# Second attention: norm applied ahead of the maximum, softmax in two halves, gate's product ahead of the out-projection, row stores ahead of the next loads

## The chip, the cores and the metric

The kernel runs on one core of one Trainium2 chip. The metric is device time in microseconds, from launch to end; the profile's span is from the first to the last instruction of one execution. A core has TensorE (PE, with its weight loads as PEld), VectorE (DVE), ScalarE (ACT), GpSimd (POOL) and SyncE (SP, which here only starts DMA transfers). Each engine runs its own list of instructions in order; semaphores tie the lists together.

## What is computed

A small vision tower on 64 images of 36 patches: patch embedding with two norms, an attention, a gated three-branch causal attention, a second attention with relative positions, and a top-1 mixture of four experts, each behind a layer norm and added to the residual `h`. The change lies in the second attention and in the gate behind it:

```python
q, k, v = (shape_heads(x @ W + b) for W, b in ((Wq, bq), (Wk, bk), (Wv, bv)))     # x: 64 x 36 x 192, 12 heads of 16
scores = einsum('bhid,bhjd->bhij', q, k) + einsum('bhid,ijhd->bhij', q, pos_k) + einsum('ijhd,bhjd->bhij', pos_q, k)
attn = softmax(scores / sqrt(D * 3.0), axis=-1)
out = einsum('bhij,bhjd->bhid', attn, v).transpose(0, 2, 1, 3).reshape(Bx, Sx, EMB) @ Wo + bo
h = h + out
x = layernorm(h)                                    # feeds the experts
expert = argmax(softmax(x @ gate_w + gate_b - gate_center))
```

## The kernel before

Three images are one tile of 108 rows, two tiles one pair; there are 11 pairs (`NP`). The program goes through four stages: embedding, first attention and gated attention in one software pipeline over the pairs; the relative terms (PE L819 to L868), which SP stores to a scratch in HBM; the second attention, again a software pipeline over the pairs; and the sort and the experts.

In the second attention one step handles three pairs at once: `a` (its scores and softmax), `b = a - 1` (its values and out-projection) and `c = a - 2` (its norm and gate). There is no planner; the order of each engine's list is written by hand, in a function `step1` for each engine. The first steps and the last are written out, those between are a loop.

- PE (`step1`, L870): scores of `a` into banks 4 and 5 (`scores`, L538, 36 matmuls); transposes of the probabilities of `b` (`turn`, L553, into banks 0, 1 and 6); value projection of the next pair, first tile (`front_v`, L532); value products of `b` (`values`, L564); second tile of the projection; transposes of the normed rows of `c` (`transpose_norm`, L522, into bank 6); out-projection of `b` (`project_out`, L579, bank 7); gate's product of `c` (L911 to L914, bank 1). `keep_clock` (L659) issues filler matmuls whose result nobody reads.
- DVE (`step1`, L1396): `bias_scores(a)` adds the relative terms to the scores (L1347, L1349) and ends with `centre` (L1054), which takes the maximum of each of the 24 groups (L1057) and subtracts it (L1059); `norm_apply(4, c)` (L1033, once a tile); `probabilities(a)` with the row sum (L1065), the reciprocal (L1067) and the product into `pp` (L1071); `add_residual(b)` (L1040) with the norm's statistics (L1022, L1026); `gate_scores(c)` (L1356).
- ACT (`step1`, L1798): copies of the transposed probabilities (L1579), spreading of the next queries into `qz` (`spread_q1`), copy of the values (`copy_values`, L1585), exponentials of `a` (L1574), copy of the transposed norm (`copy_norm`, L1547), copy and spreading of v (L1555, L1562).
- POOL: for each pair the norm's power (`power(4, i)`, L1852 and L1854), then `spread_k1(i + 3)`, which waits for the scores of the pair before and writes the masked keys (L2002 and L2005, products of two SBUF tensors into SBUF).
- SP (loop at L437): loads of the relative terms (`load_terms`, L405), of the next pair's norm (`load_norm`, L396), store of v (`store_v`, L337), the two row stores of pair `i - 3` (`store_rows`, L417 for `h`, L421 for the normed rows; the second waits for `norm_apply` of that pair), a part of the experts' weights (`load_experts`, L427), load of v (`load_v`, L346).

`norm_apply(4, c)` writes both tiles into `xn_b`, waits until the rows of the pair before have been stored, and its rows are what `transpose_norm(4, c)` on PE waits for. In the first attention the same `norm_apply` runs for other norms (into `xn_a` and `xn_b`), and POOL computes that stage's gate with small instructions (L1903 among them).

## Time and profile before

| | us |
|---|---|
| device time, median of 3 runs (lowest to highest) | 656.45 (650.96 to 660.94) |
| the profiled execution's own device time | 653.9 |
| its span, first to last instruction | 652.1 |
| busy in the span: PE, DVE, ACT, POOL | 585.2, 412.3, 256.5, 266.5 |
| chain that ended last: share of PE, DVE, issue, POOL | 38%, 19%, 17%, 13% |
| mean granted TensorE clock of the span | 0.954 |

How to read it: TensorE is busy for nine tenths of the span, but its matmul records are pipelined, so busy is not the same as at its peak, and fillers count as busy. The granted clock is 1.00 at 2.4 GHz and 0.50 at 1.2 GHz. The chain of waits is followed back from the last instruction, at each step to what released it. "Issue" in it is time for which the profile shows no wait. Of the kernel's stages, the second attention takes 390.6 to 518.8 us of the span.

### The profile page before, as it was taken

Reading aid. Unit: us, or ns where it says so; the run is one execution under the profiler, and the core shown is the slowest. Engines: PE = TensorE matmul, PEld = TensorE weight load, DVE = VectorE, ACT = ScalarE, POOL = GpSimd, SP = SyncE. Lnnn points to the kernel's source line nnn. Section 1 sums busy time; section 2 is a strip of 40 time slices with the busy share of each in tenths; the row PEclk is TensorE's granted clock in tenths of the full one; section 3 lists DMA queues with packets and bytes.
Section 4 is the critical chain, followed back from the end, with each engine's and each line's share of the span. In section 5 each row is a group of like instructions: output and inputs, shape, how many; then the busy total and the mean of one; then the engine's idle time right before and its main releaser. Section 6 shows DMA issues by size and latency. Waiting matters only on the chain.

```text
span 652.1 us, 19076 instructions
## 1 busy us (share of the span) xinstructions
PE 585.2 (90%) x7088; PEld 517.5 (79%) x7089; DVE 412.3 (63%) x883; ACT 256.5 (39%) x690; POOL 266.5 (41%) x461
## 2 busy tenths in 40 slices
PE   7879899999999999999999886898998759999994
PEld 6768788888888888887777775687887539999993
DVE  4457677777778787776753592868888372443431
ACT  2244554555545455642533301545556202112210
POOL 3122553727346372643552001424422126766762
PEclk9889999999999999998899977979999869999998
DMA  7401202011110111000000064347766101112110
GB/s 253 179 21 42 64 12 63 16 56 41 41 61 10 61 33 49 21 11 21 12 1 22 4 211 142 99 142 205 213 183 177 42 9 45 50 54 60 55 42 12
DMA packets 27352, 46.23 MB, mean 71 GB/s; under 512 B 4070, under 2 KB 21278, under 8 KB 27182
## 3 DMA queue, kind: packets, MB, share of 16 engines
q1 hardware_dynamic: 23854, 36.70, 18.9%
q0 software_dynamic: 3024, 5.32, 2.8%
q10 hardware_dynamic: 432, 3.63, 1.5%
q8 instruction: 30, 0.49, 0.3%
q14 instruction: 12, 0.10, 0.0%
HBM read 31.22 MB, written 15.29 MB: 71 GB/s over the span
## 4 chain that ended last, share of the span: by engine, by line
PE 38%; DVE 19%; issue 17%; POOL 13%; DVEq 3%; ACT 1%; DMA 1%; POOLq 1%; SPq 0%; ACTq 0%
PE ps L549 8%; PE ps L964 6%; PE ps L460 4%; PE ps L978 4%; DVE col L1057 3%; DVEq L1513 2%; PE ps L506 2%; PE ps L528 2%; DVE xn_b L1033 2%; PE ps L827 2%; DVE big L1332 2%; DVE col L1065 2%; POOL col L1863 2%; PE ps L662 2%; DVE sc_a L1130 1%
## 5 line engine op out<-in xcount | busy, mean ns | idle before, releaser
L1852 POOL TENSOR_SCALAR col<-col 108x2 f32<-108x2 f32 x44 | 10.9, 248 | 147.0 <-DVE col L1026 144.8
L964 PE MATMUL ps<-kT_all,big 96*128 96x128 f32 x504 | 60.5, 276 | 1.7 <-DVE big L1496 1.7
L964 PEld LDWEIGHTS ps<-kT_all,big 96*128 96x128 f32 x504 | 57.9, 190 | 3.7 <-DVE big L1496 3.7
L1832 ACT ACTIVATE big<-ps 128x384 f32<-128x384 f32 x42 | 20.6, 491 | 99.7 <-PE ps L964 99.7
L549 PE MATMUL ps<-kblk,qz 64*108 64x144 f32 x792 | 58.5, 302 | 1.3 <-POOL kblk L2005 1.3
L549 PEld LDWEIGHTS ps<-kblk,qz 64*108 64x108 f32 x792 | 53.4, 182 | 4.1 <-issue 2.6
L506 PE MATMUL ps<-tokc,xg 128*108 128x192 f32 x264 | 48.1, 327 | 1.0 <-DVE xg L1086 1.0
L978 PE MATMUL ps<-big 128*128 x252 | 44.3, 326 | 0.0
L506 PEld LDWEIGHTS ps<-tokc,xg 128*108 128x108 f32 x264 | 42.4, 173 | 1.5 <-DMA tokc<-tok_in 1.1
L460 PE MATMUL ps<-wc,xnT_a 97*108 97x192 f32 (+1 forms) x176 | 37.1, 346 | 6.3 <-DMA xnT_a<-rel_scratch 6.3
L1579 ACT ACTIVATE pTa<-ps 100x432 f32<-100x432 f32 x66 | 30.2, 531 | 31.5 <-PE ps L559 31.5
L1574 ACT ACTIVATE pr_a<-sc_a 108x864 f32<-108x864 f32 x22 | 20.3, 924 | 56.6 <-DVE sc_a L1059 56.5
L2002 POOL TENSOR_TENSOR kblk<-kT_all,head_mask 128x864 f32<-128x864 f32 x11 | 17.9, 1627 | 57.7 <-PE ps L549 52.6
L978 PEld LDWEIGHTS ps<-big 128*128 128x128 f32 x252 | 40.5, 190 | 0.0
L460 PE MATMUL ps<-wc,oT 97*108 97x192 f32 (+1 forms) x176 | 35.0, 343 | 1.1 <-ACT oT L1585 1.1
L1859 POOL TENSOR_TENSOR col<-col,mhalf 108x1 f32<-108x1 f32 x22 | 12.2, 555 | 55.8 <-DVE col L1093 50.0
L460 PEld LDWEIGHTS ps<-wc,xnT_a 97*108 97x108 f32 (+1 forms) x176 | 27.9, 178 | 8.6 <-issue 6.5
L2023 POOL DMA_INDIRECT kT_all<-xn_rows,ids x21 | 27.0, 1288 | 18.6 <-issue 16.8
L2039 POOL DMA_INDIRECT out<-kT_all,ids x21 | 23.6, 1126 | 25.4 <-DVE kT_all L1510 20.4
L1854 POOL TENSOR_TENSOR col<-col,mhalf 108x2 f32<-108x2 f32 x44 | 31.6, 719 | 3.7
L662 PE MATMUL ps<-tokc 128*128 128x432 f32 x64 | 30.9, 611 | 1.2 <-DVE sc L1356 1.2
L460 PEld LDWEIGHTS ps<-wc,oT 97*108 97x108 f32 (+1 forms) x176 | 29.0, 181 | 3.0 <-issue 2.5
(228 smaller groups left out, 1397.5 us busy)
## 6 DMA issues: line engine op xcount, KB each, us to landing
x_sb<-x_in SPq DMA_DIRECT2D x22, 324.0 KB, 3.1
big<-moe_in SPq DMA_DIRECT2D x8, 672.0 KB, 6.2
wc<-w_in ACTq DMA_DIRECT2D x1, 2833.5 KB, 9.7
rel_scratch<-big SPq DMA_DIRECT2D x6, 445.5 KB
xg<-rel_scratch SPq DMA_DIRECT2D x11, 243.0 KB
rel_scratch<-big SPq DMA_DIRECT2D x11, 162.0 KB
big<-rel_scratch SPq DMA_DIRECT2D x11, 162.0 KB
rel_scratch<-xnT_c SPq DMA_DIRECT2D x11, 162.0 KB, 2.0
```

Source lines behind the costliest of these rows:

```text
L460: last = nc.tensor.matmul(dst, lhs[0:rows, c, :], weights[0:rows, c, :], start=(c == 0), stop=(c == 1))
L506: nc.tensor.matmul(bk(u)[0:TT, 0:C], xg[:, u, k * TT:(k + 1) * TT], wt[:, k, :], start=(k == 0), stop=(k == KF - 1))
L549: last = nc.tensor.matmul(dst, q[rows, i0:i0 + TT], k[rows, :, j0:j0 + NTOK], start=(b == 0), stop=(b == GI - 1))
L662: nc.tensor.matmul(bk(n)[:, 0:432], ident, tokw("wt")[:, 0:432], start=True, stop=True)
L964: last = nc.tensor.matmul(bank(u, m // 3)[:, m % 3 * TM:(m % 3 + 1) * TM], w1_now[0:HC + c, u, c, m * 128:(m + 1) * 128], mxT[0:HC + c, u, ...
L978: last = nc.tensor.matmul(bank(u, 3)[:, 0:C], hidT[:, u, m * TM:(m + 1) * TM], w2[:, bass.ds(e, 1), m, :].rearrange("p e n -> p (e n)"), s ...
L1574: A.activation(pr_a[:], sc_a[:], ACT.Exp, scale=scale).then_inc(sem["exped"], 1)
L1579: A.activation(pTa[:, 4 * n:4 * n + 4, :], bk(banks[n])[0:SLOT, 0:4 * TT].rearrange("p (k t) -> p k t", k=4), ACT.Copy)\
L1832: A.activation(hidT[:, u, half * 3 * TM:(half + 1) * 3 * TM], bank(u, half)[:, 0:3 * TM], ACT.Gelu).then_inc(sem["hid_ready"], 1)
L1854: G.tensor_tensor(pair_cols(c0 + 12), pair_cols(c0 + 11), mhalf[0:TT].unsqueeze(2), ALU.pow)\
L2023: return G.indirect_dma_start(dst[:, k % 2, :], None, rows[:, :], bass.IndirectOffsetOnAxis(ap=ids[:, k:k + 1], axis=0), bounds_check=NT_T ...
L2039: G.indirect_dma_start(out[:, :], bass.IndirectOffsetOnAxis(ap=ids[:, k:k + 1], axis=0), my[:, k % 2, :], None, bounds_check=NT_TOK - 1, o ...
```

## The change

In DVE's `step1` the maximum and the subtraction leave `bias_scores` and come behind `norm_apply`; subtraction, exponentials and row sum are made in two halves of 432 columns (one tile of the pair each), with semaphores of their own (`row_max1`, `centred1`, `exped1`, `row_sum1`); the product into `pp` stays whole. On PE, `transpose_norm` moves ahead of `values`, and the gate's product ahead of `project_out`; the transposes go to bank 3 in place of 6; the scores of pair 0 and the value projections of pairs 0 and 1 stand ahead of the steps; fillers change in number and place. On ACT, the copy of the transposed norm moves ahead of the copy of the values in the full steps. On SP, the row stores move ahead of the next norm's load. POOL's list is unchanged. Left out of the diff is only the list of semaphore names.

```diff
@@ -274,7 +274,7 @@
         norm_at = {0: 16, 1: 64, 2: 64, 4: 64}
         norm_out = {0: xn_a, 1: xn_b, 2: xn_b, 4: xn_b}
         norm_outT = {0: xnT_a, 1: xnT_b, 2: xnT_c, 4: xnT_b}
-        norm_bank = {0: 2, 1: 7, 2: 6, 4: 6}
+        norm_bank = {0: 2, 1: 7, 2: 6, 4: 3}
         V0, V1 = 2, 2
         TURN0, TURN_LAST, TURN1, TURN1_LAST = (6, 7, 2), (6, 5, 2), (0, 1, 6), (0, 4, 6)
         rel_flat = rel2.rearrange("t p x -> (t p x)")
@@ -436,14 +436,14 @@
                 load_v(i, 1)
             with sp.Fori(3, NP - 1) as i:
                 load_terms(i)
+                store_rows(i - 3)
                 load_norm(i + 1)
                 store_v(i, 1)
-                store_rows(i - 3)
                 load_experts(i - 3)
                 load_v(i, 1)
             load_terms(NP - 1)
+            store_rows(NP - 4)
             store_v(NP - 1, 1)
-            store_rows(NP - 4)
             load_experts(NP - 4)
             load_v(NP - 1, 1)
             store_rows(NP - 3)
@@ -867,56 +867,66 @@
                 high_terms(4 * ((g + 1) % 2), qT_high, pk_pairs, g)
             pe.wait_ge(sem["rel_dve"], 18)
 
+            def gate_product(c):
+
+                pe.wait_ge(xnT_s[4], c + 1)
+                for u in range(2):
+                    last = project_tokens(bk(1)[0:TT, u * NE:(u + 1) * NE], xnT_b[:, u], slab("gate"))
+                last.then_inc(sem["gate_ps"], 1)
+
             def step1(a, b, c, n=None, idle=0):
 
                 if a is not None:
                     if b is not None:
                         pe.wait_ge(sem["biased2"], a)
                     scores(NP + a)
-                    keep_clock(1, idle)
+                    keep_clock(3, idle)
                 if b is not None:
-                    if c is not None:
-                        pe.wait_ge(xnT_s[4], c)
                     if a is None:
                         pe.wait_ge(sem["biased2"], NP)
                     elif c is not None:
                         pe.wait_ge(sem["choice_step"], c)
                     turn(NP + b, TURN1 if a is not None else TURN1_LAST)
-                    if a is None:
-                        keep_clock(2, 1)
                 if n is not None:
                     pe.wait_ge(sem["load_xnT"], n * 16 + 16)
                     pe.wait_ge(sem["v_copied"], NP + n)
                     front_v(slab("v1"), V1, (0,))
-                elif a is not None:
-                    keep_clock(3, 1)
+                elif b is not None:
+                    pe.wait_ge(sem["v_copied"], 2 * NP)
+                    keep_clock(V1, 1)
+                if c is not None:
+                    pe.wait_ge(xnT_s[4], c)
+                    if a is not None:
+                        transpose_norm(4, c)
                 if b is not None:
                     pe.wait_ge(sem["vblk_ready"], NP + b + 1)
                     pe.wait_ge(sem["pT_ready"], 3 * (NP + b) + 3)
                     values(NP + b, 0)
                 if n is not None:
                     front_v(slab("v1"), V1, (1,))
-                if c is not None and b is not None:
-                    transpose_norm(4, c)
                 if c is not None:
+                    if a is not None:
+                        gate_product(c)
+                    else:
+                        if b is None:
+                            keep_clock(V1, 3)
+                        transpose_norm(4, c)
                     pe.wait_ge(sem["h3"], c + 1)
-                    pe.wait_ge(sem["choice_step"], c)
                 if b is not None:
                     project_out(NP + b, slab("o1"), 7)
-                if c is not None:
+                if c is not None and a is None:
                     if b is None:
-                        keep_clock(2, 3)
-                        transpose_norm(4, c)
-                        keep_clock(2, 1)
-                    pe.wait_ge(xnT_s[4], c + 1)
-                    for u in range(2):
-                        last = project_tokens(bk(1)[0:TT, u * NE:(u + 1) * NE], xnT_b[:, u], slab("gate"))
-                    last.then_inc(sem["gate_ps"], 1)
-
+                        keep_clock(V1, 1)
+                    pe.wait_ge(sem["choice_step"], c)
+                    gate_product(c)
+
+            step1(0, None, None)
             pe.wait_ge(sem["load_xnT"], 16)
             front_v(slab("v1"), V1)
-            step1(0, None, None, 1)
-            step1(1, 0, None, 2, 4)
+            pe.wait_ge(sem["load_xnT"], 32)
+            pe.wait_ge(sem["v_copied"], NP + 1)
+            front_v(slab("v1"), V1)
+            step1(1, 0, None, 2, 2)
             step1(2, 1, 0, 3)
             with pe.Fori(1, NP - 3) as i:
                 step1(i + 2, i + 1, i, i + 3)
@@ -1348,7 +1358,31 @@
                                 rel_t[:, :, 0:288].rearrange("p u (s x) -> p s u x", s=2), ALU.add)
                 V.tensor_tensor(by_side[:, :, 2], scored[:, :, 2], rel_t[:, :, 288:432], ALU.add)\
                     .then_inc(sem["biased2"], 1)
-                centre(NP + i, sem["biased2"], i + 1)
+
+            halves = [slice(s * H * NTOK, (s + 1) * H * NTOK) for s in range(2)]
+
+            def centre1(i):
+                dve.wait_ge(sem["biased2"], i + 1)
+                V.tensor_reduce(row_max, all_scores, AX, ALU.max).then_inc(sem["row_max1"], 1)
+                dve.wait_ge(sem["row_max1"], i + 1)
+                for s in range(2):
+                    part = sc_a[:, halves[s]].rearrange("p (g j) -> p g j", j=NTOK)
+                    V.tensor_tensor(part, part, row_max[:, s * H:(s + 1) * H].unsqueeze(2).broadcast_to([TT, H, NTOK]),
+                                    ALU.subtract).then_inc(sem["centred1"], 1)
+
+            def probabilities1(i):
+                for s in range(2):
+                    dve.wait_ge(sem["exped1"], 2 * i + 1 + s)
+                    V.tensor_reduce(row_sum[:, s * H:(s + 1) * H],
+                                    pr_a[:, halves[s]].rearrange("p (g j) -> p g j", j=NTOK), AX, ALU.add)\
+                        .then_inc(sem["row_sum1"], 1)
+                dve.wait_ge(sem["row_sum1"], 3 * i + 2)
+                V.reciprocal(row_sum, row_sum).then_inc(sem["row_sum1"], 1)
+                dve.wait_ge(sem["row_sum1"], 3 * i + 3)
+                V.tensor_tensor(pp[:].rearrange("p (g x) -> p g x", x=64)[:, :, 0:NTOK],
+                                pr_a[:].rearrange("p (g j) -> p g j", j=NTOK),
+                                row_sum.unsqueeze(2).broadcast_to([TT, 2 * H, NTOK]), ALU.mult)\
+                    .then_inc(sem["pn_ready"], 1)
 
             def gate_scores(i):
                 dve.wait_ge(sem["gate_ps"], i + 1)
@@ -1402,7 +1436,8 @@
                         plain(dve)
                     norm_apply(4, c)
                 if a is not None:
-                    probabilities(NP + a)
+                    centre1(a)
+                    probabilities1(a)
                 if b is not None:
                     add_residual(b, sem["y_ps"], NP + b, 7, sem["h3"], 4)
                 if c is not None:
@@ -1572,6 +1607,13 @@
             def exponentials(at, scale):
                 act.wait_ge(sem["centred"], at + 1)
                 A.activation(pr_a[:], sc_a[:], ACT.Exp, scale=scale).then_inc(sem["exped"], 1)
+
+            def exponentials1(i):
+                for s in range(2):
+                    part = slice(s * H * NTOK, (s + 1) * H * NTOK)
+                    act.wait_ge(sem["centred1"], 2 * i + 1 + s)
+                    A.activation(pr_a[:, part], sc_a[:, part], ACT.Exp, scale=1.0 / (3.0 * D) ** 0.5)\
+                        .then_inc(sem["exped1"], 1)
 
             def copy_turned(at, n, banks):
 
@@ -1801,11 +1843,13 @@
                         copy_turned(NP + b, m, TURN1 if a is not None else TURN1_LAST)
                 if n is not None:
                     spread_q1(n)
+                if c is not None and a is not None:
+                    copy_norm(4, c)
                 if b is not None:
                     copy_values(NP + b, 0)
                 if a is not None:
-                    exponentials(NP + a, 1.0 / (3.0 * D) ** 0.5)
-                if c is not None:
+                    exponentials1(a)
+                elif c is not None:
                     copy_norm(4, c)
                 if n is not None:
                     copy_v(NP + n, V1, 1)
```

## Rows read from the trace of the kernel before

**Rows 1.** Busy us by stretch: PE, PEld, DVE, ACT, POOL; PEclk, DMA share, GB/s
```profile
418.00:432.20 14.20, 11.94 (x149) 11.05 (x150) 9.77 (x19) 5.43 (x11) 4.31 (x6) 0.76 0.48 139
432.20:498.40 66.20, 60.66 (x1037) 54.76 (x1038) 57.12 (x105) 38.37 (x77) 23.19 (x28) 1.00 0.67 188
498.40:518.80 20.40, 17.03 (x232) 12.86 (x232) 10.77 (x26) 8.73 (x15) 2.34 (x5) 0.92 0.29 89
```

**Rows 2.** Chain that ended last, one loop step: start us, us, what
```profile
473.73 0.67 DVE xn_b L1033 x2
...
475.02 1.98 PE ps L460 x16
477.00 2.41 PE ps L549 x36
```

**Rows 3.** Timeline, same step: start us, us, engine line op names xcount [idle before]
```profile
470.40 1.62 POOL L2002 TENSOR_TENSOR kblk<-kT_all,head_mask 128x864 f32<-128x864 f32 x1
...
471.95 0.98 PE L573 MATMUL ps<-pTa,vblk 100*32 100x36 f32 x72
471.99 0.90 POOL L2005 TENSOR_TENSOR kblk<-kT_all,head_mask 128x432 f32<-128x432 f32 x1
472.30 1.50 DVE L1059 TENSOR_TENSOR sc_a<-sc_a,col 108x864 f32<-108x864 f32 x1
...
474.44 0.57 PE L528 MATMUL ps<-tokc,xn_b 108*96 108x108 f32 x4 [0.68 <-DVE xn_b L1033]
```

**Rows 4.** Timeline of the second attention's first steps
```profile
395.26 0.77 SPq L405 DMA_DIRECT2D xg<-rel_scratch  x2
...
408.19 1.97 DVE L1071 TENSOR_TENSOR pp<-pr_a,col 108x864 f32<-108x864 f32 x1
...
409.20 1.72 POOL L2005 TENSOR_TENSOR kblk<-kT_all,head_mask 128x432 f32<-128x432 f32 x1
...
420.96 2.38 DVE L1059 TENSOR_TENSOR sc_a<-sc_a,col 108x864 f32<-108x864 f32 x1
...
421.52 0.91 POOL L2005 TENSOR_TENSOR kblk<-kT_all,head_mask 128x432 f32<-128x432 f32 x1
...
423.97 0.58 PE L528 MATMUL ps<-tokc,xn_b 108*96 108x108 f32 x4 [2.14 <-DVE xn_b L1033]
```

**Rows 5.** Line L1033: duration ns min/median/max, first and last start us, forms
```profile
L1033 DVE TENSOR_SCALAR xn_b<-hres,col x66: 367/374/380, 48.8 to 513.9; 108x192 f32 x44, 108x192 f32<-108x192 f32 x22
```

**Rows 6.** Timeline, first attention: L1903 beside L1033, and undisturbed
```profile
263.89 0.38 DVE L1033 TENSOR_SCALAR xn_a<-hres,col 108x192 f32 x1 [1.52 <-POOL col L1854]
264.01 0.64 POOL L1903 TENSOR_SCALAR gs<-gs 108x1 f32<-108x1 f32 x1 [0.18 <-POOL gs L1893]
...
332.19 0.38 POOL L1903 TENSOR_SCALAR gs<-gs 108x1 f32<-108x1 f32 x1 [0.18 <-POOL gs L1893]
```

**Rows 7.** Chain that ended last, the slow first step
```profile
424.55 3.34 PE ps L460 x16
427.89 4.32 PE ps L549 x36
```

**Rows 8.** Groups by shape, 402 to 518: busy us, mean ns, idle before
```profile
L1579 ACT ACTIVATE pTa<-ps 100x432 f32<-100x432 f32 x33 | 15.1, 530 | 28.9 <-PE ps L559 28.9
...
L1347 DVE TENSOR_TENSOR sc_a<-ps,xg 108x576 f32<-108x576 f32 x11 | 8.3, 757 | 18.9 <-PE ps L549 18.9
...
L1349 DVE TENSOR_TENSOR sc_a<-ps,xg 108x288 f32<-108x288 f32 x11 | 4.9, 446 | 0.0
```

**Rows 9.** Chain that ended last, start of the second attention
```profile
392.77 2.85 DMA xnT_a<-rel_scratch
...
395.75 2.86 PE ps L460 x8
398.62 3.62 PE ps L549 x36
```

**Rows 10.** Chain that ended last, tail of the second attention
```profile
512.62 3.62 PE ps L662 x6
```

More of the change, by code:

```diff
@@ L92, in build @@
             h0 h1 h2 h3 q_ps k_ps v_ps v_copied v_saved v_loaded vblk_ready qz_ready kblk_ready s_ps biased biased2
-            row_max centred exped row_sum pn_ready pt_ps pT_ready o_ps oT_ready y_ps
+            row_max centred exped row_sum row_max1 centred1 exped1 row_sum1 pn_ready pt_ps pT_ready o_ps oT_ready y_ps
             f_qk_ps f_g1_ps f_v_ps f_copied f_v_copied f_g1_ready f_conv_step f_conv_ready f_q0_ready
```

## The prediction

> **What bounds the kernel now.** I read first the busy times by stretch, to find where the second attention lies and which engine is full there. Behind its start come one slow step of 14.20 us (418.0 to 432.2, mean granted clock 0.76), then 66.20 us for seven alike (9.46 each, clock 1.00), and a tail of 20.40 us behind the last scores [rows 1]. In the seven, TensorE is busy for 60.66 of 66.20 us and VectorE for 57.12: no engine has more than a tenth to give, and a gain must come out of one wait.
>
> The chain that ended last shows which. Call E the end of a step's score matmuls, N the time from E to the end of both norm applications (L1033), P the length of a step. In the step shown E is 469.93, and L1033 ends at 473.73 + 0.67 = 474.40, so N = 4.47. Behind it the chain has four transposes (from 474.44), the out-projection with the gate's product (1.98), and the next scores (2.41, ending at 479.41): 4.97 us. With a hand-over of 0.04, P = N + 5.01 = 9.48 [rows 2, 3].
>
> The timeline of the step shows what lies under N. TensorE transposes the probabilities, does the first half of the value projection, the value products (from 471.95) and the second half, and only then idles, for 0.68 us up to 474.44 [rows 3]. So from 471.95 to 473.76, 1.81 us of its work is hidden under the wait for L1033. And VectorE's subtraction L1059 takes 1.50 us beside GpSimd's L2005 [rows 3]; by the column price below it takes 1.06 alone.
>
> **The change, part by part.**
>
> *TensorE's order.* The norm's transposes move ahead of the value products, the gate's product ahead of the out-projection. No matmul is added in the loop. But the 1.81 us that filled the wait now stand behind the transposes: P = N + 5.01 + 1.81 = N + 6.82. So the change wins in a step only if N falls below 9.48 - 6.82 = 2.66. TensorE's floor is 9.48 - 0.68 = 8.80. The gate's product needs ScalarE's copy of the transposed rows, and the out-projection its copy of the value products; each is 432 columns, about 0.53 [rows 8], and now has at least one half projection of TensorE over it. Without that cover each would cost its 0.53 a step. The new bank (3 for 6) only takes a wait off `turn`.
>
> *VectorE's order.* L1033 now follows the two bias additions, 757 and 446 ns [rows 8]. These start 0.13 behind E and overlap a little, so L1033 is called at about E + 1.3. Its factor is ready: GpSimd's L2002 stands behind the power in its queue and starts at 470.40, E + 0.47 [rows 3]. Undisturbed the pair takes 0.67 [rows 2]: N = 2.0, just when TensorE has done the turn and the first half (471.95, E + 2.0), and P is the floor.
>
> *But GpSimd is then spreading keys*, L2002 for 1.62 us and L2005 for 0.90 behind it [rows 3]. Before, L1033 started at 473.73, behind L2005's end at 472.89; now it is called while L2002 runs. What that costs no row shows directly. From below it is nothing: L1033 took 367 to 380 ns in all 66 executions into `xn_b`, though none lay beside so long a GpSimd instruction [rows 5]. From above it is the whole spread, as for L1059: called at 420.96, it ended at 423.34, 0.91 behind L2005's end at 422.43. L1071, called at 408.19, got in between the two, and L2005 waited instead (1.72) [rows 4]. Is L1033 of that kind? GpSimd's L1903 takes 0.38 undisturbed, and 0.64 where L1033 starts just ahead of it [rows 6]: L1033 does hold GpSimd off, so I read the two as excluding each other. I take the upper value. VectorE's work from L1033 to the next statistics grows by the maximum (1.06) and two half subtractions (1.2) less a wait for the exponential, P behind N grows by 1.81; so the power ends within 0.1 of where it did against E. I put L2002 at E + 0.55 to 2.17, L2005 to 3.05, L1033 behind it: N = 3.6. Then P = 10.42, 0.96 above the mean of the seven.
>
> What the rows show of L1033 itself, never stretched, would give the floor, and 640.5 us by the sum of (a) below. The Trainium skill speaks against that: by "VectorE: DVE Perf Modes", section "Mode 2×_2P", an fp32 tensor-scalar instruction from SBUF to SBUF uses both read ports, and by "SBUF — State Buffer", section "SBUF: two separate sides", such an instruction and a GpSimd one exclude each other for a whole instruction. By that the sum is my 653.0.
>
> *Softmax in halves.* One more subtraction, one more row sum, one more exponential. From 757 ns at 576 columns and 446 at 288, a column costs 1.08 ns and an instruction 0.13 us [rows 8]; a half of 432 columns takes 0.60, and the two splits on VectorE cost 0.26 of busy time. VectorE now has 57.12 / 7 = 8.16 us a step [rows 1]; with 0.26 more and the 0.44 that L1059 lost it comes to 8.0, under either P. ScalarE's half exponential is near its 432-column copy, 530 ns [rows 8], and ends about as the second subtraction does. Worth nothing by itself; were VectorE the bound, 0.26 a step lost.
>
> *SyncE's order.* The two row stores now stand ahead of the next norm's load and the store of v. The second waits for L1033, E + 3.6, and is through by about E + 4.4. The norm's load behind it waits for the second half of the value projection in any case (now E + 5.9), so nothing queued comes later, and the experts' part and the load of v keep their places. The stores land long before the next L1033, which waits for them, at P + 1.3. Price nothing; without that slack, the store's lateness one to one.
>
> *Start.* The scores of pair 0 no longer queue behind the first norm's load, so the bias starts when its terms, issued at 395.26 [rows 4], have landed: about 398.3 if they take the norm load's 2.85 us, where the scores now end at 402.24 [rows 9]. But the second value projection then waits for the second norm's load, to about 401, behind idle time in which I expect the half clock: eight matmuls took 2.86 at 395.75 and the scores behind them 3.62 [rows 9], against 2.41 at the full clock [rows 2]. 401 + 2.86 + 3.4 + two fillers (about 1.5) puts the first turn near 409; now it stands behind L1071's end at 410.16 [rows 4]. Gain 1.1 to 4.6 (if the clock doesn't fall); I take 1.8.
>
> *First step.* Its chain had the projections at 3.34 and the scores at 4.32 us [rows 7] because the clock fell behind 2.14 us of idle TensorE, ahead of the transposes at 423.97 [rows 4]. With N = 3.6 that idle time is about 1.6. I take the fall as avoided: 14.20 becomes 10.42, a gain of 3.8.
>
> *Tail.* No keys are spread any more, so L1033 is free. The three fillers at 512.62 that took 3.62 us [rows 10], with the last transposes queued behind them, now start right behind the gate's product, 1.2 us or more earlier, and at the full clock take half. Gain 1.2 (half clock again) to 2.5 (then the last norm bounds); I take 2.0 of the 20.40.
>
> **Sum.** First step -3.8; seven steps 7 x 0.96 = +6.7; start -1.8; tail -2.0: -0.9. The profiled execution took 653.9 us: 653.0. That execution lies 2.55 us under the median of the three runs (656.45), which the range takes in.
>
> **Rivals.**
> (a) *GpSimd and L1033 don't exclude each other* (for it: L1033's constant duration; against it: L1903's lengthening). P = 8.80 + 0.05 of hand-over: eight steps 70.8 for 80.4, -9.6, with start and tail -13.4: 640.5, about 2% faster.
> (b) *L1033 gets in between L2002 and L2005*, as L1071 did. N = 2.17 + 0.6 = 2.75, P = 9.57: eight steps 76.6, -3.8, and -7.6 in all: 646.3. Mixtures lie between this and 653.
> (c) *Slower: the clock falls again and again.* TensorE now idles 1.6 us in each step instead of 0.68; 2.14 brought the half clock, 0.68 never did. One fall costs what the slow step shows: (3.34 - 1.98) + (4.32 - 2.41) = 3.3 us. One makes 656.3, above the time before; four 666; from five on (669.5) it is over 2% slower.
> (d) *The new order does nothing for N*: L1033 comes as late as before, P = 4.47 + 6.82 = 11.3, eight steps 90.4, +10.0, and 660.1 in all. It takes a store or a power that comes late; the slack above speaks against it.
>
> **Chances.** My forecast 0.47 (650 to 657 by itself), (a) 0.15, (b) and mixtures 0.25, (c) and (d) 0.13. The predicted time is 653.0; the range, 642 to 664, leaves out most of (a) and over three falls. About 2% is what a measurement of this kernel can tell from no change. Faster by more: most of (a), 0.12. Slower by more: five falls or (d) with one or two, 0.06. Within: 0.82.
>
> **What would show it.** In the changed profile: L1033 starting near E + 1.3 and stretched to 1 us or more beside L2002 and L2005 (forecast), at 0.37 (a), or stretched by less with L2005 lengthened (b); idle time ahead of the transposes of about 1.6, 0 or 0.8 us; steps of 10.4, 8.85 or 9.6. No score group of 4.3 us in the first step; one later means (c). I am wrong if a step is not N + 6.82, if L1033 is called later than E + 1.5, or if the spread starts behind it.

## The result

The changed kernel takes 1.0115 times the time of the kernel before, 95% interval 1.0088 to 1.0142: some 7.5 us more (0.0115 x 655.39), where 0.9 us less was forecast. The medians over all executions are 668.89 us (21 runs, 656.66 to 678.06) and 655.39 us (21 runs, 650.04 to 662.50). The executions of the changed kernel lie in two groups, ten at 656.7 to 663.9 and eleven at 668.9 to 678.1; the ratio goes by the first, and the profiled execution (674.11 us, span 672.3) is of the second.

Line numbers have moved: L1033 is now L1043, L1347 and L1349 are L1357 and L1359, the maximum is L1366, the two half subtractions L1370, the two half sums L1376, the gate scores L1390, GpSimd's L2002 and L2005 are L2046 and L2049.

The busy times by stretch, which answer to [rows 1] (first step, seven steps, tail; columns as there):

```profile
427.20:438.60 11.40, 8.63 (x148) 7.69 (x148) 10.26 (x20) 5.41 (x12) 3.41 (x5) 1.00 0.46 119
438.60:520.10 81.50, 70.82 (x1038) 63.10 (x1036) 65.17 (x119) 37.88 (x84) 23.77 (x29) 0.87 0.56 165
520.10:539.10 19.00, 16.05 (x234) 11.81 (x232) 10.85 (x29) 8.81 (x16) 2.73 (x6) 1.00 0.24 74
```

The first step lost its fall of the clock (11.40 for 14.20 us, granted clock 1.00), the tail is 19.00 for 20.40. But the seven steps take 81.50 for 66.20 us, and their mean granted clock is 0.87 where it was 1.00. TensorE is busy for 70.82 us there with the same products that took 60.66: of the 15.3 us more, 10.2 are slower products and 5.1 are waiting.

The timeline of one step, which answers to [rows 3] (E, the end of the scores, is 485.85):

```profile
486.15 0.76 DVE L1357 TENSOR_TENSOR sc_a<-ps,xg 108x576 f32<-108x576 f32 x1 [0.32 <-PE ps L549]
486.77 1.62 POOL L2046 TENSOR_TENSOR kblk<-kT_all,head_mask 128x864 f32<-128x864 f32 x1
486.82 0.45 DVE L1359 TENSOR_TENSOR sc_a<-ps,xg 108x288 f32<-108x288 f32 x1
487.19 2.48 DVE L1043 TENSOR_SCALAR xn_b<-hres,col 108x192 f32 x2
488.36 0.90 POOL L2049 TENSOR_TENSOR kblk<-kT_all,head_mask 128x432 f32<-128x432 f32 x1
489.72 0.57 PE L528 MATMUL ps<-tokc,xn_b 108*96 108x108 f32 x4 [1.80 <-DVE xn_b L1043]
```

The norm (L1043) is called at E + 1.34, while GpSimd spreads keys (L2046 and L2049). The pair takes 2.48 us in place of 0.67 and ends behind L2049: N = 489.67 - 485.85 = 3.82. TensorE's four transposes start after 1.80 us of idle time.

What that idle time does, in TensorE's timeline of another step (start us, us):

```profile
442.48 0.58 PE L528 MATMUL ps<-tokc,xn_b 108*96 108x108 f32 x4 [1.89 <-DVE xn_b L1043]
442.99 0.98 PE L573 MATMUL ps<-pTa,vblk 100*32 100x36 f32 x72
443.90 1.36 PE L460 MATMUL ps<-wc,xnT_a 96*108 96x192 f32 x4
445.05 1.47 PE L460 MATMUL ps<-wc,xnT_b 96*108 96x4 f32 x8
446.38 2.87 PE L460 MATMUL ps<-wc,oT 96*108 96x192 f32 x8
449.19 3.34 PE L549 MATMUL ps<-kblk,qz 64*108 64x144 f32 x36
```

The out-projection takes 2.87 us (1.54 elsewhere) and the scores 3.34 (2.46). TensorE's stretches around it (length, busy time, granted clock, DMA share, GB/s):

```profile
438.60:443.90 5.30, 3.40 (x95) 1.00 0.74 245
443.90:452.50 8.60, 8.60 (x64) 0.60 0.53 155
452.50:462.20 9.70, 8.67 (x150) 1.00 0.53 142
```

Of the clock's two levels, 2.4 and 1.2 GHz, most of the 8.60 us are at the lower; the clock is up again when the step ends. The step took 13.92 us (E from 438.61 to 452.53). The step behind it, with E at 452.53:

```profile
452.78 1.63 POOL L2046 TENSOR_TENSOR kblk<-kT_all,head_mask 128x864 f32<-128x864 f32 x1 [0.57 <-PE ps L549]
453.72 1.68 DVE L1043 TENSOR_SCALAR xn_b<-hres,col 108x192 f32 x2
454.36 0.92 POOL L2049 TENSOR_TENSOR kblk<-kT_all,head_mask 128x432 f32<-128x432 f32 x1
455.45 0.58 PE L528 MATMUL ps<-tokc,xn_b 108*96 108x108 f32 x4 [1.03 <-DVE xn_b L1043]
```

A fall comes three times in the eight steps, with scores of 3.34, 3.60 and 3.47 us at 449.19, 472.55 and 506.94. A step without a fall and behind an undisturbed one takes 10.65 = N + 6.82; one behind a fall 9.70, since there the statistics and with them GpSimd's power are done earlier against E, the spread starts almost at once (L2046 at E + 0.25), and the idle time is 1.03 us. So a fall costs 13.92 + 9.70 - 2 x 10.65 = 2.3 us net.

### The profile page after: what moved, and what is told of

Same layout as the page of the kernel before. It is cut to its first block, busy times and chain, and to the rows that moved or that the text cites. A ratio compares the mean times of both kernels' runs of the same rounds, so it can differ in the third digit from the quotient of the medians.

```text
span 672.3 us, 19127 instructions
## 1 busy us (share of the span) xinstructions
PE 604.4 (90%) x7084; PEld 533.3 (79%) x7085; DVE 421.0 (63%) x905; ACT 256.2 (38%) x701; POOL 265.5 (39%) x461
## 3 DMA queue, kind: packets, MB, share of 16 engines
q1 hardware_dynamic: 23854, 36.70, 18.2%
q0 software_dynamic: 3024, 5.32, 2.7%
## 4 chain that ended last, share of the span: by engine, by line
PE 41%; DVE 18%; issue 15%; POOL 12%; DVEq 3%; DMA 1%; ACT 1%; POOLq 1%; SPq 0%; ACTq 0%
PE ps L460 7%; PE ps L549 7%; PE ps L974 6%; PE ps L988 4%; DVE xn_b L1043 4%; PE ps L506 3%; DVEq L1548 2%; PE ps L528 2%; PE ps L476 2%; DVE big L1342 2%; PE ps L827 2%; PE ps L839 2%; PE ps L573 2%; POOL col L1907 2%; DVE sc_a L1140 1%
## 5 line engine op out<-in xcount | busy, mean ns | idle before, releaser
L506 PE MATMUL ps<-tokc,xg 128*108 128x192 f32 x264 | 52.0, 345 | 1.4 <-DVE xg L1096 1.4
L506 PEld LDWEIGHTS ps<-tokc,xg 128*108 128x108 f32 x264 | 46.2, 186 | 2.3 <-DMA tokc<-tok_in 1.5
L460 PE MATMUL ps<-wc,xnT_a 97*108 97x192 f32 (+1 forms) x176 | 42.1, 381 | 4.1 <-DMA xnT_a<-rel_scratch 4.1
L1043 DVE TENSOR_SCALAR xn_b<-hres,col 108x192 f32 (+1 forms) x66 | 34.5, 564 | 14.2 <-issue 7.5
L460 PE MATMUL ps<-wc,oT 97*108 97x192 f32 (+1 forms) x176 | 39.0, 371 | 1.2 <-ACT oT L1627 1.1
L2046 POOL TENSOR_TENSOR kblk<-kT_all,head_mask 128x864 f32<-128x864 f32 x11 | 17.9, 1626 | 55.2 <-PE ps L549 50.1
L1903 POOL TENSOR_TENSOR col<-col,mhalf 108x1 f32<-108x1 f32 x22 | 12.2, 554 | 69.6 <-DVE col L1103 64.2
L460 PEld LDWEIGHTS ps<-wc,xnT_a 97*108 97x108 f32 (+1 forms) x176 | 31.3, 197 | 7.3 <-DMA xnT_a<-rel_scratch 4.6
L460 PEld LDWEIGHTS ps<-wc,oT 97*108 97x108 f32 (+1 forms) x176 | 31.7, 196 | 3.4 <-issue 2.7
L528 PE MATMUL ps<-tokc,xn_b 108*96 108x108 f32 x132 | 19.2, 270 | 15.3 <-DVE xn_b L1043 15.1
```

The costliest lines, as they stand in the source:

```text
L460: last = nc.tensor.matmul(dst, lhs[0:rows, c, :], weights[0:rows, c, :], start=(c == 0), stop=(c == 1))
L506: nc.tensor.matmul(bk(u)[0:TT, 0:C], xg[:, u, k * TT:(k + 1) * TT], wt[:, k, :], start=(k == 0), stop=(k == KF - 1))
L528: last = nc.tensor.transpose(bk(norm_bank[k] if n is None else n)[0:HC, at:at + TT], norm_out[k][:, u, c * HC:(c + 1) * HC], ident[0:TT, 0 ...
L1043: V.tensor_scalar(norm_out[k][:, u, :], hres[:, i * 2 + u, :], c1(u, c0 + 8), c1(u, c0 + 12), ALU.subtract, ALU.mult).then_inc(xn_s[k], 1)
```

## The experiments

Of each profiled execution I read three stages in the same way: the start, from the end of TensorE's last relative terms (L839) to E of the third scores; the eight steps from there to E of the last scores; the tail from there to the start of the last gate scores on VectorE. "Step" is one undisturbed step late in the loop. All in us; the ratio is to the kernel before, with its 95% interval.

| kernel | start | 8 steps | tail | sum | step | ratio |
|---|---|---|---|---|---|---|
| before | 28.5 | 80.4 | 20.2 | 129.1 | 9.48 | |
| before, again | 30.3 | 80.1 | 18.7 | 129.1 | 9.48 | |
| after | 24.8 | 92.9 | 18.8 | 136.5 | 10.65 | 1.0115 (1.0088 to 1.0142) |
| after, again | 25.7 | 96.2 | 18.6 | 140.5 | 10.65 | |
| a_no_spread | 26.5 | 71.1 | 18.7 | 116.3 | 8.84 | 0.988 (0.9816 to 0.9945) |
| a_spread_late | 26.8 | 78.8 | 19.9 | 125.5 | 9.98 | 0.995 (0.9898 to 1.0001) |
| a_fillers | 25.3 | 85.9 | 19.9 | 131.1 | 10.65 | 1.0089 (1.0041 to 1.0137) |
| a_old_pe | 26.4 | 81.5 | 20.3 | 128.2 | 10.29 | 1.0002 (0.9967 to 1.0037) |
| c_split_high_first | 26.6 | 71.1 | 20.9 | 118.6 | 8.83 | 0.9861 (0.9725 to 0.9998) |
| c_split_low_first | 24.9 | 73.3 | 19.1 | 117.3 | 9.18 | 0.9908 (0.9857 to 0.996) |
| b_halves | 28.7 | 78.7 | 20.1 | 127.5 | 9.31 | |
| b_start | 25.5 | 80.4 | 20.3 | 126.2 | 9.48 | 0.9985 (0.9934 to 1.0036) |
| d_split_old_pe | 25.0 | 76.4 | 21.1 | 122.5 | 9.68 | 0.9872 (0.9801 to 0.9943) |
| d_split_start | 25.1 | 71.1 | 20.1 | 116.3 | 8.83 | 0.9819 (0.9776 to 0.9862) |
| e_split_old_both | 27.3 | 69.2 | 18.2 | 114.7 | 8.60 | 0.9758 (0.9665 to 0.9851) |
| e_b_halves_split | 28.3 | 73.1 | 18.4 | 119.8 | 9.11 | 0.9864 (0.9791 to 0.9937) |

**The same two kernels once more.** 

> The kernel after, unchanged, in one more profiled execution. Open: whether the 13 us that the first profiled execution lost ahead of the second attention, in instructions that the change doesn't touch, go with the change. If they are chance, the second attention starts 3 us or more away from 403.5 us here, and its eight steps still hold two to four falls of the clock and 89 to 96 us. If they go with the change, it starts near 403.5 again.

> The kernel before, unchanged, in one more profiled execution. If the time ahead of the second attention is chance, it differs from 390.6 us by some microseconds here too; the eight steps from the third scores to the last take 80.4 us again, with one fall of the clock in the first of them.

The first profiled execution of after had been 13 us longer than that of before already ahead of the second attention (the last L839 ended at 402.4 for 389.5). The stretch from 20 to 60 us, in code that the change doesn't touch, first execution and second:

```profile
20.00:60.00 40.00, 36.22 (x263) 30.86 (x263) 16.55 (x37) 12.20 (x44) 5.23 (x8) 0.73 0.17 51
20.00:60.00 40.00, 36.22 (x334) 31.02 (x333) 21.50 (x50) 14.68 (x48) 5.95 (x9) 0.92 0.22 66
```

The second ran at 0.92 there, began its first scores at 388.29 in place of 403.59 and took 662.90 us in all. So the 13 us are chance. The steps are not: 96.2 us, four falls. Over the two executions, 10 steps had an idle time of 1.79 to 2.77 us ahead of the transposes, and the clock fell behind 7 of them; 6 had 1.03 to 1.05, and it fell behind none. Length alone doesn't decide among the 10: the longest, 2.77 us in the first step of each execution, brought a fall in one of the two. The kernel before came out as expected, with 80.1 us for the eight steps and one fall, in the first of them.

**Without the spread.** All but 4 of 108 columns of the keys' spread are left out, from the fourth pair on:

```diff
-                spread_k1(i + 3)
+                spread_k1(i + 3, 4)
```

> The kernel after, with GpSimd's spreading of the masked keys (kblk, kblk2) from the fourth pair of tiles on cut to the first 4 of 108 columns, so most keys of the second attention stay those of an earlier pair: that part of the computation is left out. What is left of the two GpSimd instructions is short. Theory (the collision of the normalization with the key spread makes N long, and the long wait makes the clock fall): the two normalizations take 0.67 us together again in place of 1.68 to 2.75, N is 2.0, a full step takes 2.0 + 6.82 = 8.85 us instead of 9.7 to 13.9, the clock falls in none of them, and the run is some 15 us below the kernel before, about 640. Rival (the halves of the softmax and their hand-overs, or the moved products, are what costs): normalizations of 0.67 us, but steps of 10 us or more, and a time within 5 us of the kernel before.

One step (E 443.10):

```profile
444.02 0.24 POOL L2047 TENSOR_TENSOR kblk<-kT_all,head_mask 128x32 f32<-128x32 f32 x1
444.44 0.66 DVE L1043 TENSOR_SCALAR xn_b<-hres,col 108x192 f32 x2
445.16 0.57 PE L528 MATMUL ps<-tokc,xn_b 108*96 108x108 f32 x4
```

Called at E + 1.34 as in after, the pair takes 0.66 us, N = 2.0, no idle time stands ahead of the transposes, and a step is 8.84 us, as the forecast priced an undisturbed norm (8.85). No clock falls in the eight steps. The collision is the cause: without it the run is 15.4 us shorter than after (1.0115 - 0.988 = 0.0235, of 655 us) and 7.9 shorter than before, and the split spread below gets the same steps with all the work kept. By the stages it is 12.8 shorter than before; the other executions of this kernel ran 2 to 6 us longer than the profiled one, and where they did is open.

**The spread behind the norm.**

```diff
                 power(4, i)
+                pool.wait_ge(xn_s[4], i * 2 + 2)
                 spread_k1(i + 3)
```

> The kernel after, with one wait more on GpSimd: the key spread of a step starts only when both normalizations of that step are done. Nothing is left out. Theory: the normalization is 0.67 us again, the spread runs from about E + 2.0 to E + 4.5 and lengthens other VectorE instructions there (maximum and subtractions) at most by that overlap; as only the normalization is waited for by TensorE in this part of the step, a step takes 8.85 us, the clock does not fall, and the run is about 15 us below the kernel before (640). Rival one: the subtractions and the maximum are stretched by the same 1 to 2 us, the probabilities come later, and the next step's transposes of the probabilities wait instead: 9.5 to 10.5 us a step, 645 to 655. Rival two (port not the cause): N stays over 3 and nothing changes, 663.

The line shown is the loop's; the first spread gets the same wait. Rival one held in its time and its steps, though not for the maximum (E 450.02):

```profile
453.08 1.04 DVE L1366 TENSOR_REDUCE col<-sc_a 108x24 f32<-108x864 f32 x1
453.47 1.63 POOL L2046 TENSOR_TENSOR kblk<-kT_all,head_mask 128x864 f32<-128x864 f32 x1 [1.35 <-DVE xn_b L1043]
454.16 2.64 DVE L1370 TENSOR_TENSOR sc_a<-sc_a,col 108x432 f32<-108x432 f32 x2
451.27 1.31 PE L559 MATMUL ps<-tokc,pp 108*100 108x108 f32 x12 [1.25 <-DVE sc L1390]
```

The maximum keeps its 1.04 us beside the spread, the two subtractions take 2.64 for 1.13. VectorE is then so full that the gate scores, last in its step, come late, and the next `turn` waits 1.25 us for them. The norm is undisturbed (0.66 us) and TensorE no longer waits for it, but VectorE comes to it late, at E + 2.48, so that N is still 3.14. The 1.5 us have only moved on VectorE.

**Fillers in the wait.**

```diff
                     if a is not None:
+                        keep_clock(3, 2)
                         transpose_norm(4, c)
```

> The kernel after, with two filler products (results unused) ahead of TensorE's transposes of the normalized tile in each full step, in the stretch where TensorE waits for the normalization. The wait itself stays: N is 3.6 where the spread collides. If the falls of the clock are caused by the idle stretch of 1.8 us behind the half projection, they are gone: every step 10.4 us (3.6 + 6.82), eight of them 83 against 92.9, so about 10 us below the kernel after and 2 to 3 below the kernel before (653, the number of the prediction). Rival: the falls come from something else in the step (they belong to the whole run's state, as those ahead of the second attention do), then two or three steps of 13.9 stay and the time is that of the kernel after or up to 5 us more.

```profile
457.91 1.61 PE L662 MATMUL ps<-tokc 128*128 128x432 f32 x4
459.88 0.57 PE L528 MATMUL ps<-tokc,xn_b 108*96 108x108 f32 x4 [0.35 <-DVE xn_b L1044]
464.20 2.46 PE L549 MATMUL ps<-kblk,qz 64*108 64x144 f32 x36
```

The norm is as late as in after, TensorE idles 0.34 to 0.44 us (1.23 in the first step), and no score group of the eight steps is above 2.46 us: the idle time makes the clock fall. The eight steps are 7.0 and 10.3 us shorter than in after's two executions, where some 10 were expected. The expected time below the kernel before did not come: the ratio says 5.8 us more (2.7 to 9.0), the stages 2.0. The profiled execution was 11.2 us above that of before, and 8.7 of them lie ahead of the second attention (the last L839 ended at 398.1 for 389.5), where the code is the same; whether the timed runs differ by the same is open. By whole times alone (1.0089 against after's 1.0115, with intervals that overlap) the fillers' gain is not shown; it is read from the steps.

**TensorE's old order.** Value products and second half stand ahead of the transposes again, and the gate's product is last. On ScalarE the values' copy stands ahead of the norm's, and both ahead of the exponentials. Of the edit, TensorE's part:

```diff
-                    if a is not None:
-                        transpose_norm(4, c)
...
                     if a is not None:
-                        gate_product(c)
+                        transpose_norm(4, c)
...
+                if c is not None and a is not None:
+                    gate_product(c)
```

> The kernel after, with TensorE's order in the full steps as it was (value products, second half of the projection, transposes of the norm, out-projection, gate product), and ScalarE's copy of the values ahead of its copy of the norm again. VectorE's new order (norm ahead of the maximum) stays, as do the halves, the new start, the new tail and the stores. Theory: the 1.81 us of value products and half projection lie under the wait for the norm again, so a step is the larger of N + 5.01 = 8.6 us and TensorE's own 8.85; TensorE is never idle for long, the clock does not fall; about 15 us below the kernel before (640). Rival: values and second half wait for the turned probabilities of ScalarE so that the transposes are late anyway, steps of 9.5 or more, 648 to 655.

```profile
449.04 1.31 PE L559 MATMUL ps<-tokc,pp 108*100 108x108 f32 x12 [1.57 <-DVE sc L1390]
450.27 2.48 DVE L1043 TENSOR_SCALAR xn_b<-hres,col 108x192 f32 x2
```

The theory's 8.85 us did not come: a step takes 10.29 us, and the time equals that of before. That lies within the rival's numbers, but not by its reason. TensorE no longer waits for the norm, but the 1.81 us by which the norm is stretched are VectorE's time too: busy for 76.43 of the 81.50 us, VectorE delivers the gate scores late. TensorE's waits of 1.48 to 1.58 us ahead of `turn` brought no fall in seven steps.

**The spread split.** One of the two key instructions waits for the norm, the other for both half subtractions. In order of execution, with the short one first (the two instructions are written as functions of their own):

```diff
+                pool.wait_ge(xn_s[4], c * 2 + 2)
                 spread_high(i)                    # kblk2, 0.91 us
+                pool.wait_ge(sem["centred1"], c * 2 + 6)
                 spread_low(i)                     # kblk, 1.63 us
```

> The kernel after, with GpSimd's key spread of a step cut in two by waits: the short instruction (kblk2, 0.91 us) starts when both normalizations are done, the long one (kblk, 1.63 us) when both halves of the subtraction are done. Nothing is left out. Theory (the spread stretches normalizations and subtractions, not the reductions): the short one runs beside the maximum, the long one beside the two sums and the reciprocal, all of which keep their lengths (1.05, 0.60, 0.60, 0.30), VectorE's step is as short as without the spread (8.8 us against 10.0 with the spread right behind the normalizations), N is 2.0, a step takes 8.85 us, and the run is that of the kernel with the cut spread, 0.988 of the kernel before. Point to watch: the long instruction ends near E + 6.4, where the next scores start; if it is late, they wait for it by up to 0.5 us a step (0.995). Rival: reductions are stretched as well, VectorE's step stays near 10, 0.995 to 1.0.

> As the split spread with the short instruction first, in the other order: the long one (1.63 us) when the normalizations are done, the short one (0.91) behind the subtractions. Nothing is left out. Theory: the long one outlasts the maximum by 0.55 us and stretches the first half of the subtraction by about that, so VectorE's step is some 9.3 us and the run 0.990 to 0.993 of the kernel before; the keys are ready by E + 5.7, so no scores wait. Rival: reductions are stretched as well: 10 us a step, 0.995 to 1.0.

The short one first:

```profile
442.24 0.66 DVE L1043 TENSOR_SCALAR xn_b<-hres,col 108x192 f32 x2
442.82 1.05 DVE L1366 TENSOR_REDUCE col<-sc_a 108x24 f32<-108x864 f32 x1
443.14 0.91 POOL L2050 TENSOR_TENSOR kblk<-kT_all,head_mask 128x432 f32<-128x432 f32 x1 [1.28 <-DVE xn_b L1043]
443.90 1.13 DVE L1370 TENSOR_TENSOR sc_a<-sc_a,col 108x432 f32<-108x432 f32 x2
445.24 1.63 POOL L2044 TENSOR_TENSOR kblk<-kT_all,head_mask 128x864 f32<-128x864 f32 x1 [1.20 <-DVE sc_a L1370]
445.51 1.11 DVE L1376 TENSOR_REDUCE col<-pr_a 108x12 f32<-108x432 f32 x2 [0.48 <-ACT pr_a L1615]
```

Nothing of VectorE is stretched, and a step is 8.83 us, as without the spread. The long one first outlasts the maximum, the subtractions take 1.84, and a step is 9.18. With all the work kept, the change now gains.

**Halves alone, start alone**, on the kernel before: L1059, its exponential and its sum replaced by the change's halves; and the first scores ahead of both projections, with two fillers for four and two single ones left out.

> The kernel before with the softmax of the second attention in two halves (subtraction, exponential and sum by side), nothing else of the change. Theory (priced at nothing in the prediction): the norm ends when the subtraction ends, as before; 9.5 us a step, the time of the kernel before within 0.3%. Rival: two instructions in place of one cost VectorE 0.1 to 0.3 us a step more ahead of the norm, N is longer and the run 1 to 3 us longer.

> The kernel before with the new start of the second attention alone (first scores ahead of both projections, two fillers in place of four). Theory: from the start of the second attention to the end of its third scores 24 to 25.3 us in place of 27.4, so 2 to 3.5 us less; the steps of 9.5 us and the one fall of the clock behind the third scores as before: 0.995 to 0.997. Rival: the two projections wait for their input one by one, and what the start gains is lost there: 1.0.

One step of the halves alone (E 446.30):

```profile
446.55 1.63 POOL L2034 TENSOR_TENSOR kblk<-kT_all,head_mask 128x864 f32<-128x864 f32 x1 [0.16 <-issue]
448.13 0.91 POOL L2037 TENSOR_TENSOR kblk<-kT_all,head_mask 128x432 f32<-128x432 f32 x1
448.69 1.33 DVE L1361 TENSOR_TENSOR sc_a<-sc_a,col 108x432 f32<-108x432 f32 x2
```

Both expectations of the halves missed: a step goes from 9.48 to 9.31, shorter and not longer. The subtraction gains nothing by being halved: it ends 0.98 us behind GpSimd's short instruction, where L1059 ended 0.91 behind it [rows 3]. But the spread starts at E + 0.25 in place of E + 0.5, since the sums, and behind them the statistics and GpSimd's power, end earlier against E (the sums at E + 5.32 for 5.94). In time that is 1.7 us at most (80.4 - 78.7), too little for the runs there are. The start is 25.5 in place of 28.5 to 30.3 us, a little over the 24 to 25.3 expected; the ratio allows that and nothing too.

**Which reordering is worth what, without the collision.** TensorE's old order again, with the split spread; then ScalarE's old order as well (exponentials ahead of the norm's copy):

> The kernel with the split key spread and TensorE's and ScalarE's order in the full steps as before the change (value products and second half of the projection ahead of the transposes of the norm). Nothing is left out. Theory: once the normalization is no longer stretched, N is 2.0 and neither order waits for it (N + 5.01 = 7.0 and N + 6.82 = 8.8 us are both within the 8.84 that TensorE's products and VectorE's instructions need by themselves), so the reordering of TensorE is worth nothing by itself: 8.84 us a step, 0.986 of the kernel before. Rival: the gate product last on TensorE delays VectorE's gate scores and with them the next turn of the probabilities, 9.0 to 9.5 us a step, 0.99.

> The kernel with the split key spread, TensorE's order in the full steps as before the change, and ScalarE's order wholly as before too (copy of the values, exponentials, copy of the norm). In the run with TensorE's old order alone the exponentials stood behind the norm's copy, which waits for the late transposes, and VectorE's sums waited 1.31 us for them. Nothing is left out. Theory: with the exponentials ahead of that copy the sums wait 0.5 us as in the new order, and a step is 8.84 to 8.95 us (0.986): TensorE's reordering by itself is worth nothing once the norm is not stretched. Rival: the gate product, last on TensorE, is late by itself and a step stays at 9.5 us or more (0.99): the reordering is worth 0.8 us a step.

```profile
441.93 0.53 ACT L1582 ACTIVATE xnT_b<-ps 96x432 f32<-96x432 f32 x1 [0.66 <-PE ps L528]
442.36 1.00 ACT L1615 ACTIVATE pr_a<-sc_a 108x432 f32<-108x432 f32 x2
```

This is ScalarE in the first of the two: the exponentials queue behind the norm's copy, which waits for the late transposes; VectorE's sums wait 1.31 us, the gate scores are late, and a step is 9.68 us, longer than either expectation. With ScalarE's order restored too, a step is 8.60 us, shorter than the 8.84 expected and than the new order's 8.83: both reorderings together lose 0.23 us a step. This kernel, with the norm first, halves, new start and split spread, has the shortest steps and the lowest ratio, 0.9758, though the interval overlaps those of its neighbours.

**The kernel before with halves and split spread alone**, the norm behind the subtractions (the short instruction beside the maximum, the long one behind the norm):

> The kernel before with the softmax in halves and the key spread split: the short instruction behind the two bias additions, beside the maximum, the long one behind the norm, beside the sums. The norm stays behind the subtractions, and TensorE's and ScalarE's orders stay. Nothing is left out. Theory: no instruction of VectorE ahead of the norm is stretched, N is 4.15 (bias 1.25, maximum 1.05, subtractions 1.2, norm 0.67), P = N + 5.01 = 9.15 against 9.30 with the halves alone, so most of the 0.64 us a step that the best order gains over the kernel before needs the norm ahead of the maximum. Rival: the norm's place doesn't matter either, steps of 8.9 us or less.

```profile
451.97 1.13 DVE L1361 TENSOR_TENSOR sc_a<-sc_a,col 108x432 f32<-108x432 f32 x2
453.02 0.67 DVE L1033 TENSOR_SCALAR xn_b<-hres,col 108x192 f32 x2
453.74 0.48 PE L528 MATMUL ps<-tokc,xn_b 108*96 108x108 f32 x3 [0.30 <-DVE xn_b L1033]
```

9.11 us a step (9.15 expected), and the slow first step is gone, 9.36 us: TensorE idles 0.59 us ahead of its transposes where it was 2.14 [rows 4]. Against 8.60, the norm's place is worth some 0.5 us a step, not shown for the place alone: the two kernels also differ in the transposes' bank, the order of the stores and the place of the long key instruction, which no run takes apart.

**Fillers at the start.** Five fillers stand behind the first scores and five between the two projections, on the kernel with the split spread (a filler is two products of L662):

```diff
-            step1(0, None, None)
+            step1(0, None, None, None, 5)
...
+            keep_clock(3, 5)
             pe.wait_ge(sem["load_xnT"], 32)
```

> The kernel with the split key spread (short instruction behind the normalizations, long one behind the subtractions), with five filler products more behind the first scores and five more between the two projections at the start, where TensorE waits 2.26 and 2.46 us for its input and its clock falls afterwards. Nothing is left out. Theory: the second scores are at full clock (2.46 us in place of 3.9), the start is 1.5 us shorter, the steps are 8.84 us as without the fillers: 0.984 of the kernel before, the shortest of all runs. Rival: the fillers run past the arrival of the input and delay the projections by as much as the clock gives back: 0.986 or a little more.

Without them, and with them:

```profile
393.29 1.83 PE L460 MATMUL ps<-wc,xnT_a 96*108 96x192 f32 x8 [2.26 <-DMA xnT_a<-rel_scratch]
397.59 2.90 PE L460 MATMUL ps<-wc,xnT_a 96*108 96x192 f32 x8 [2.46 <-DMA xnT_a<-rel_scratch]
400.41 4.53 PE L549 MATMUL ps<-kblk,qz 64*108 64x144 f32 x36
```

```profile
396.82 3.89 PE L662 MATMUL ps<-tokc 128*128 128x432 f32 x10
401.86 3.79 PE L662 MATMUL ps<-tokc 128*128 128x432 f32 x10
406.89 2.46 PE L549 MATMUL ps<-kblk,qz 64*108 64x144 f32 x36
```

The second scores are at the full clock, and the start is 25.1 in place of 26.6 us, shorter by the 1.5 expected; whether the whole gains, the two intervals don't tell.

## Why the prediction was wrong

By the stages of the two first profiled executions the change brought -3.7 us at the start, +12.5 in the eight steps and -1.4 in the tail; the forecast had -1.8, +2.9 and -2.0. The miss is in the steps.

**What bounds, and P.** Right: P = N + 6.82 gives 10.64 with the measured N of 3.82, and 8.82 with 2.0; behind a fall 2.87 gives 9.69 (9.70). With the norm in its old place P = N + 5.01 still holds (9.31 with N = 4.30 in b_halves, 9.11 with 4.10 in e_b_halves_split). The floor of 8.80 is not one: e_split_old_both takes 8.60 us a step.

**The collision.** Right in kind, and chosen against the constant duration in [rows 5]: L1043 is called at E + 1.34 (E + 1.3 said) and waits for both key instructions. By the Trainium skill, "SBUF — State Buffer", section "SBUF: two separate sides", a VectorE instruction with two SBUF inputs is excluded as well by a GpSimd one that reads SBUF. The runs agree: a half subtraction beside the long key instruction takes 1.32 us (c_split_low_first) where 0.61 is its own, while reductions (1.05, 0.60) keep their length. Called 0.14 to 0.43 us into L2046, the pair waited for L2049 too; behind a fall, called 0.92 to 0.94 into it, the first of the pair got in between and the second waited. What decides is open: in the kernel before, L1059, called at 420.96 and 1.03 us into L2002, waited for both, and L1071, called at 408.19 and 0.58 into it, got in between [rows 4]. L2049's end sets N either way, so rival (b), N = 2.75 in every step, fell.

**The size of N.** Wrong by 0.2: N = 3.82 for 3.6. I put the power's end within 0.1 of where it stood against E; the spread started at E + 0.92 where I had E + 0.55. Over seven steps that is 1.5 us.

**The clock.** This is the step that failed. "With N = 3.6 that idle time is about 1.6. I take the fall as avoided", for the first step, and rival (c) with part of 0.13 for the rest. The idle time is 1.80 (2.77 in the first step), and in 7 of 10 such steps the clock fell. The rows then bracketed the forecast's 1.6, with 0.68 without and 2.14 with a fall, and a value between them deserved even odds, not the safe side. In the kernels with the norm in its old place the clock fell behind each of four such waits, 2.14 us in before, before again and b_start and 1.92 in b_halves. The eight steps were forecast at 7 x 10.42 + 10.42 = 83.4 and took 92.9 and 96.2; without falls, with the fillers, 85.9. So 7 to 10 us of the miss are the falls; 2.5 (85.9 - 83.4) are N, 1.0 of it in the first step (11.4 us), where the norm was called at E + 1.77. A fall's price, 3.3, was right but gross: the next step gives about 1 us back.

**Start.** Mis-sized: 28.5 became 24.8 and 25.7, -2.8 to -3.7 for -1.8 and within the bounds of 1.1 to 4.6. Against the second execution of before (30.3) it is -4.6 to -5.5.

**Tail.** Wrong: -2.0 was read from an execution whose tail was in part at the lower clock (0.92 [rows 1]). In the second one of before (1.00 there) the fillers took 2.41 us in place of 3.62 [rows 10], so not half of it, and in after they take the same:

```profile
512.42 2.41 PE L662 MATMUL ps<-tokc 128*128 128x432 f32 x6 [1.23 <-DVE sc L1356]
```

```profile
533.45 2.42 PE L662 MATMUL ps<-tokc 128*128 128x432 f32 x6
536.57 0.57 PE L528 MATMUL ps<-tokc,xn_b 108*96 108x108 f32 x4 [0.70 <-DVE xn_b L1043]
```

The transposes then wait 0.70 us for the last norm, which the forecast had as the limit of a larger gain. The tails are 18.7 and 18.6 to 18.8: the change gains nothing there.

**Halves** were priced at nothing; alone they are worth 0.17 us a step, because the sums end earlier and the keys' spread with them. **Stores**: nothing, as priced: L1043 follows L1359 at once in the seven steps, and 0.23 us later in the first, where the norm's power comes late. **VectorE** "comes to 8.0, under either P" left out that the stretch is VectorE's time too, which bounds a_old_pe and, on the subtractions, a_spread_late. It cost the forecast nothing, but the expectation of a_old_pe missed by 1.4 us a step.

## What to carry to other kernels

When an instruction is moved to an earlier place, ask which instructions of other engines run at that place, not only whether its inputs are ready; here moving GpSimd's work to where VectorE reduces took 1.8 us off a step (10.65 to 8.83), while the reordering of TensorE and ScalarE lost 0.23. And where a wait grows on TensorE, price the clock's fall with its real odds: a wait can be cheap by itself and cost more in the products behind it.

## What was not expected of the hardware

The same instructions ahead of the second attention ended (the last L839) between 384.3 and 402.8 us in the 16 profiled executions; the granted clock from 20 to 60 us was 1.00 in the earliest of them (a_spread_late) and 0.72 in the latest (e_b_halves_split). And idle times of 1.48 to 1.58 us ahead of `turn` brought the clock down in none of seven steps, where 1.79 to 1.89 behind the first half projection did in six of eight: whether length or place decides, no run here separates.
